# A contraction padded from 16 to 128 rows: spreading the gates over the experts' rows in a mixture of experts

### What is the reference?

```python
probs = jax.nn.softmax(flat @ router_w.T, axis=-1)
topk_probs, topk_idx = jax.lax.top_k(probs, 2)
topk_probs = topk_probs / (jnp.sum(topk_probs, axis=-1, keepdims=True) + 1e-09)
gates = jnp.einsum('nk,nke->ne', topk_probs, jax.nn.one_hot(topk_idx, 8))
h1 = jnp.einsum('nc,ehc->neh', flat, w1)
h3 = jnp.einsum('nc,ehc->neh', flat, w3)
h = jax.nn.silu(h1) * h3
y = jnp.einsum('neh,ech->nec', h, w2)
out = jnp.einsum('ne,nec->nc', gates, y)
```

### What was edited?

`owner`, its staging buffer and `gT` of the first mixture get 128 partitions in place of 16, and the copy of `gT` takes all 128 rows of the transposed blocks. Rows 16 to 127 of `gT` are the zeros that the blocks hold already; rows 16 to 127 of `owner` are made zero by a memset of its staging buffer on GpSimd, which the load of `owner` now waits for. The spread then contracts over 128 rows. The second mixture keeps 16.

```diff
@@ -798,9 +798,9 @@
 
 
 
-    def __init__(self, nc, buf, sem, ident, rank, ps_misc, top, bias=None):
+    def __init__(self, nc, buf, sem, ident, rank, ps_misc, top, bias=None, rows=2 * E8):
         self.nc, self.ident, self.rank, self.ps = nc, ident, rank, ps_misc
-        self.top, self.bias = top, bias
+        self.top, self.bias, self.rows = top, bias, rows
         wide = [P, GROUP, E8]
         self.logits, self.e, self.probs = buf("logits", wide), buf("expo", wide), buf("probs", wide)
         self.eq, self.oh, self.rest = buf("eq", wide), buf("one_hot", wide), buf("rest", wide)
@@ -809,7 +809,7 @@
         self.p1, self.p2, self.km = buf("p1", [P, GROUP]), buf("p2", [P, GROUP]), buf("kmax", [P, GROUP])
         self.logits_T = buf("logits_T", [P, GN])
         self.parts = buf("gate_parts", [P, GROUP, P], F32R)
-        self.gT = buf("gate_T", [2 * E8, 2, GN], F32R)
+        self.gT = buf("gate_T", [rows, 2, GN], F32R)
         self.chain = sem("gate_chain")
         self.zeroed = sem("gate_parts_zeroed")
         self.logits_made = sem("logits_made")
@@ -940,7 +940,7 @@
 
     def take(self, dve, g, b):
         dve.wait_ge(self.turned, g + 1)
-        self.nc.vector.tensor_copy(self.gT[:, b, :], self.ps[0:2 * E8, :]).then_inc(self.gT_ready, 1)
+        self.nc.vector.tensor_copy(self.gT[:, b, :], self.ps[0:self.rows, :]).then_inc(self.gT_ready, 1)
 
 
 def mix_silu(nc, norm, ins, ahead, ahead_landed, x_sb, ident, signals):
@@ -961,8 +961,9 @@
 
         wr, w1, w3, w2 = ([buf(name + part, shape, F32R) for part in ("_hi", "_lo")] for name, shape in
                           (("wr", [P, P]), ("w1", [P, PAD0]), ("w3", [P, PAD0]), ("w2", [P, CH0, C])))
-        owner = buf("owner", [2 * E8, PAD0], F32R)
-        w2_stage, owner_stage = buf("w2_stage", [P, CH0, C]), buf("owner_stage", [2 * E8, PAD0])
+        owner = buf("owner", [P, PAD0], F32R)
+        w2_stage, owner_stage = buf("w2_stage", [P, CH0, C]), buf("owner_stage", [P, PAD0])
+        owner_zeroed = sem("owner_zeroed")
         rank = buf("rank", [P, GROUP, E8])
         owner_landed, w2_landed = sem("owner_landed"), sem("w2_landed")
         split = Split(nc, sem, [(ahead[0], *wr, ahead_landed, 48), (ahead[1], *w1, ahead_landed, 48),
@@ -980,7 +981,7 @@
         ps_g = [psum(f"g_{i}") for i in range(2)]
         ps_y, ps_misc = psum("y"), psum("misc")
         norm.place(buf, ps_misc)
-        gates = Gates(nc, buf, sem, ident, rank, ps_misc, top=2)
+        gates = Gates(nc, buf, sem, ident, rank, ps_misc, top=2, rows=P)
         rank_landed = sem("rank_landed")
         h1_made = sem("h1_made")
         h3_made = sem("h3_made")
@@ -1007,7 +1008,8 @@
 
         @block.sync
         def _(sp):
-            sp.dma_start(every(owner_stage), ins["owner"]).then_inc(owner_landed, 16)
+            sp.wait_ge(owner_zeroed, 1)
+            sp.dma_start(owner_stage[0:2 * E8, :], ins["owner"]).then_inc(owner_landed, 16)
             sp.dma_start(every(w2_stage), ins["L0_ffn_w2"].rearrange("(h p) c -> p h c", p=P)).then_inc(w2_landed, 16)
             sp.dma_start(rank[:, :, :], ins["rank"]).then_inc(rank_landed, 16)
             signals.clear(sp)
@@ -1146,6 +1148,7 @@
                     if c == 3 and not last:
                         norm.root(pool, g + 1)
 
+            nc.gpsimd.memset(owner_stage[:, :], 0.0).then_inc(owner_zeroed, 1)
             split.lo(pool, W3)
             split.lo(pool, W2)
             groups(pool, step)
```

### What did one profiled run look like?

How to read it: one execution, slowest core, us unless ns; L and a number is a source line. 1 busy time by engine, 2 the same in 40 slices (tenths; PEclk the granted TensorE clock), 3 DMA queues, 4 the chain that set the end, 5 groups by cost and what they waited for, 6 DMA issues and landing times. The chain is left out here.

```text
span 1743.9 us, 22774 instructions
## 1 busy us (share of the span) xinstructions
PE 1422.7 (82%) x7963; PEld 1168.5 (67%) x7963; DVE 1257.6 (72%) x1991; ACT 804.4 (46%) x1065; POOL 854.1 (49%) x510
## 2 busy tenths in 40 slices
PE   5137878779879999999999982678787894999998
PEld 5137777679846666666666672568686893777776
DVE  4658798897766676676666549798989793566654
ACT  4356777765534444444444320345454564322230
POOL 1016767678754444444454410477777893221120
PEclk9658999899969999999999955899899996999999
DMA  9999999940000000000000040211110000000000
GB/s 293 289 280 291 287 280 292 291 133 1 13 26 1 1 1 1 1 1 0 0 1 1 1 157 1 85 44 54 37 49 25 1 2 1 7 7 7 12 6 13
DMA packets 119367, 130.35 MB, mean 75 GB/s; under 512 B 71168, under 2 KB 76176, under 8 KB 118992
## 3 DMA queue, kind: packets, MB, share of 16 engines
q1 hardware_dynamic: 119264, 129.04, 25.2%
HBM read 93.37 MB, written 18.87 MB: 64 GB/s over the span
## 5 line engine op out<-in xcount | busy, mean ns | idle before, releaser
L1144 POOL TENSOR_TENSOR mix_ag_lo<-mix_ag,mix_ag_hi 128x512 fp32r<-128x512 f32 x176 | 227.0, 1290 | 271.1 <-ACT mix_ag_hi L1105 270.7
L308 POOL TENSOR_TENSOR L0p<-L0p,L0adj 128x1024 f32<-128x1024 f32 x120 | 262.0, 2198 | 182.2 <-DVE L0p L507 182.2
L308 POOL TENSOR_TENSOR L1p<-L1p,L1adj 128x1024 f32<-128x1024 f32 x120 | 261.8, 2197 | 147.3 <-DVE L1p L507 147.3
L632 PE MATMUL L0o<-L0hrow,L0p 128*128 128x129 f32 x2048 | 257.7, 287 | 54.6 <-ACT L0p L375 54.5
L632 PE MATMUL L1o<-L1hrow,L1p 128*128 128x129 f32 x2048 | 251.8, 283 | 49.9 <-ACT L1p L375 49.9
L632 PEld LDWEIGHTS L0o<-L0hrow,L0p 128*128 128x128 f32 x2048 | 248.0, 201 | 63.6 <-ACT L0p L375 62.7
L632 PEld LDWEIGHTS L1o<-L1hrow,L1p 128*128 128x128 f32 x2048 | 241.5, 197 | 59.4 <-ACT L1p L375 59.1
L1172 DVE TENSOR_TENSOR mix_a<-mix_h,mix_s 128x512 f32<-128x512 f32 x176 | 121.6, 691 | 158.7 <-PE mix_g L1043 146.0
L375 ACT ACTIVATE L1p<-L1p,L1s 128x1024 f32<-128x1024 f32 x128 | 145.8, 1147 | 163.3 <-POOL L1p L308 155.3
L1112 ACT ACTIVATE mix_s<-mix_h 128x512 f32<-128x512 f32 x176 | 105.1, 597 | 233.4 <-PE mix_h L678 233.3
L375 ACT ACTIVATE L0p<-L0p,L0s 128x1024 f32<-128x1024 f32 x128 | 146.1, 1146 | 89.1 <-POOL L0p L308 83.3
(11 more groups left out here) (219 smaller groups left out, 2320.9 us busy)
## 6 DMA issues: line engine op xcount, KB each, us to landing
L0chunk<-in_adj SPq DMA_DIRECT2D x128, 512.0 KB, 6.3
adj_turned<-L0adj SPq DMA_DIRECT2D x32, 512.0 KB, 8.1
L1adj<-adj_turned SPq DMA_DIRECT2D x32, 512.0 KB, 3.3
L0ahead_w<-in_L_ffn_w SPq DMA_DIRECT2D x2, 1408.0 KB, 13.1
x_sb<-in_x SPq DMA_DIRECT2D x4, 512.0 KB, 4.8
out<-x_sb SPq DMA_DIRECT2D x8, 256.0 KB, 2.1
L1ahead_wd_a<-in_Wd_by_unit SPq DMA_DIRECT2D x1, 1024.0 KB, 7.8
L1ahead_wd_b<-in_Wd_by_unit SPq DMA_DIRECT2D x1, 1024.0 KB, 9.3
```

Source lines behind the costliest of these rows:

```text
L308: nc.gpsimd.tensor_tensor(slot, slot, edges(n), ALU.add).then_inc(pool_masked, 1)
L632: done = nc.tensor.matmul(out_at(r), p[:, n % RING, r * P:(r + 1) * P], hrow[:, t, :], start=False, stop=(t == TILES - 1 and r in (2, 5, 7)))
L1144: nc.gpsimd.tensor_tensor(ag_lo[:, i, :], ag[:, c % 2, :], ag_hi[:, i, :].bitcast(F32), ALU.subtract).then_inc(lo_done, 1)
```

### How long did it take before?

| what | before |
|---|---|
| time, median of 3 runs | 1729.94 us (1728.88 to 1738.63) |
| the profiled execution: its own time, its span | 1745.69 us, 1743.9 us |
| mean granted TensorE clock | 0.909 |
| TensorE matmul busy | 1422.7 us (82%) |
| TensorE weight load busy | 1168.5 us (67%) |
| VectorE busy | 1257.6 us (72%) |
| ScalarE busy | 804.4 us (46%) |
| GpSimd busy | 854.1 us (49%) |

### What was expected?

The prediction took TensorE to bound the first mixture. 69 us less 13 given back less 3 at the start made 53 us off, 1677 us predicted, between 1655 and 1705; faster by over 1% had 0.88.

### Did it help?

Change in run time: -2.7%.

| | before | after |
|---|---|---|
| median | 1730.34 us (4 runs, 1728.88 to 1738.63) | 1691.58 us (4 runs, 1689.33 to 1695.21) |
| ratio | | 0.9727, 95% interval 0.969 to 0.9765 |
| span of the profiled execution | 1743.9 us | 1689.1 us |

The account below looks back on a forecast made before the run.

Parts of the forecast that it names:

- an even pace of TensorE: First mixture, steps around the 16-row spread: at 0.233 us each a chunk takes 2.33 us; 0.39 us times 176 chunks, 69 us off.
- given back to VectorE: First mixture, chunks with bunched gate work: VectorE overruns at 2.33 us a chunk; 2 us for each of seven groups, 12 to 15 us.
- 3 us at the start: Mixture's start: owner's load waits for GpSimd's fill of zeros, the load of the ranks queues behind it; about 3 us lost.
- the rival that the slow steps come from the waits ahead of the adding matmul and from issue: First mixture, around the spread: not the change of rows; nothing gained, the later start stays, 1733 us; no chance of its own.

### Why was the prediction right on the cause and the sign, and off on two of its terms?

The prediction was 1677 us, from 69 us for an even pace of TensorE, less 13 us given back to VectorE, less 3 us at the start, with a range of 1655 to 1705 us. The time was 1691.58 us, ratio 0.9727 (0.969 to 0.9765).

**The main cause: alternating the number of contraction rows cost TensorE 0.4 us a chunk, and it is gone.** As forecast, the cost lay in going from 128 rows to 16 and back: ahead of the spread and behind it the weights weren't loaded under the matmul in front (0.37 us of waiting for nothing but issue at the spread), and the chunk of ten matmuls took 2.72 us. With 128 rows all steps are 0.23 us and the chunk takes 2.32 us; 0.4 us times 176 chunks is 70 us, the 69 of the forecast. Three findings single the switch out. With 64 rows, and all else as in the changed kernel, the chunk still took 2.72 us and the kernel 1738.78 us, 1.0022 of the kernel before (0.9993 to 1.0051); the waits and the order of issue are the same at 64 and at 128 rows, so the rival that the slow steps come from the waits ahead of the adding matmul and from issue, by which nothing would have been gained (1733 us), falls too. With each spread of 16 rows made twice the second one cost only an even 0.23 us, and the kernel 35 us, not the 110 us of a matmul that is slow by itself. And the second mixture of the kernel before has eight matmuls of 16 rows in a row; its weight loads:

```profile
1541.35 0.19 PEld L678 LDWEIGHTS mix_y<-mix_wd_b_hi,mix_H_lo 128*128 128x128 f32 x1
1541.91 0.18 PEld L1328 LDWEIGHTS mix_bias<-mix_bd_hi,mix_gate_T 16*128 16x128 f32 x1 [0.37 <-issue]
1542.02 0.18 PEld L1329 LDWEIGHTS mix_bias<-mix_bd_lo,mix_gate_T 16*128 16x128 f32 x1
1542.13 0.19 PEld L1328 LDWEIGHTS mix_bias<-mix_bd_hi,mix_gate_T 16*128 16x128 f32 x1
```

Only the first load of 16 rows waits 0.37 us; the others follow at 0.11 us. This row could have been read ahead of the result. The Trainium skill, TensorEngine Tiling (Array Packing), Key Properties, says that changing the tiling mode, not just the tile, drains TensorE. The traces agree: 0.4 us for there and back, at 16 rows and at 64. That the engine drains is the page's word; the traces show only the late loads and starts.

**The step that was mis-sized: what is given back.** Of the 70 us only 47.4 stay. That is the stretch from the first spread to the last with 64 rows, 494.7 us, against 447.3 with 128; the two kernels differ in that size alone, the clock rose early in both, and the medians of their runs, 1738.78 and 1691.58 us, lie 47.2 us apart. So 22.6 us are given back, not 13. The mechanism is the one forecast: VectorE's small operations for the gates are bunched in a few chunks of each group, and at the faster pace TensorE catches up with them. The size was wrong: the forecast took 2 us for each group, and by the starts of the spreads in these two traces the second to the seventh group give back 3.0 to 3.1 us each, and the last one, in which no next group's gates are worked, 0.3 us. One such place in the kernel after, first GpSimd and VectorE, then TensorE in the timeline:

```profile
885.38 1.30 POOL L1146 TENSOR_TENSOR mix_ag_lo<-mix_ag,mix_ag_hi 128x512 fp32r<-128x512 f32 x1 [2.23 <-ACT mix_ag_hi L1107]
...
885.67 1.05 DVE L884 TENSOR_TENSOR mix_one_hot<-mix_eq,mix_kmax 128x32 f32<-128x32 f32 x1
886.76 0.69 DVE L1175 TENSOR_TENSOR mix_a<-mix_h,mix_s 128x512 f32<-128x512 f32 x1
887.48 0.69 DVE L1178 TENSOR_TENSOR mix_ag<-mix_g,mix_a 128x512 f32<-128x512 f32 x1
```

```profile
886.90 0.40 PE L678 MATMUL mix_h<-mix_xT_hi,mix_w_lo 128*128 128x512 f32 x1
888.23 0.50 PE L676 MATMUL mix_h<-mix_xT_hi,mix_w_hi 128*128 128x512 f32 x1 [0.93 <-DVE mix_ag L1178]
888.57 0.39 PE L677 MATMUL mix_h<-mix_xT_lo,mix_w_hi 128*128 128x512 f32 x1
```

VectorE has no gap from the selection through its two products, and the h3 of a later chunk waits for the second product to free its buffer. The step takes 1.33 us in place of 0.23, and the one after it 0.34, since the waiting matmul's weights weren't loaded ahead either. The selection's last operation takes 1.05 us here in place of 0.19 and ends within 0.1 us of GpSimd's split above it. Two more operations of the same bunch do so too (1.18 and 1.31 us), so some 3 us of VectorE's time in a group go this way, in the kernel before as well. What moving them apart would bring wasn't tried.

By the starts of the spreads the 22.6 us can be placed. Summed over the eight groups, against 0.4 us saved at every chunk, the 19th to the 22nd of a group's 22 chunks give back 5.0, 8.6, 3.3 and 2.1 us, the first and the fourth 1.3 us each, and all others together 1.0 us. With the second selection and most of the weighing left out the stretch shortened by 16.0 us with 128 rows, but by 4.8 us with 16 rows: 11.2 us of the 22.6 are these operations. Between the two kernels without them, at 16 and at 128 rows, the 8.6 and the 3.3 us are down to 0.1 and 0.0. The rest stays: 5.0 us at the 19th chunk, where the h3 waits for VectorE's product behind the first selection, and 2.2 and 1.5 us at the 22nd and the first, around the next group's first spread, which waits for VectorE's copy of the gates. What holds the fourth chunk isn't shown.

The normalisation's bunch on VectorE is no part of it. One of its operations takes 716 ns in place of 420 at the faster pace (before and then after), but the sixth to the eighth chunks, in which it runs, give back 0.1 us in all.

```profile
L772 DVE TENSOR_SCALAR L0mix_xn<-x_sb,L0mix_mv,L0mix_rstd 128x128 f32 x16 | 5.8, 420 | 0.0
```

```profile
L772 DVE TENSOR_SCALAR L0mix_xn<-x_sb,L0mix_mv,L0mix_rstd 128x128 f32 x16 | 10.5, 716 | 0.0
```

**The step that failed: 3 us lost at the start.** Nothing was lost. From the first transposes of the mixture to the first spread it took 24.4 us before (475.65 to 500.02) and 24.4 us after (473.01 to 497.42), though the fill took 2.45 us and VectorE waited longer for the ranks (3.12 us in place of 1.42). In both traces the gates' chain hangs further on, on one VectorE operation that ends within 0.1 us of GpSimd's split of w2. Before and then after:

```profile
488.54 6.18 POOL L706 TENSOR_TENSOR mix_w_lo<-mix_w_stage,mix_w_hi 128x2816 fp32r<-128x2816 f32 x1
...
488.88 5.89 DVE L881 TENSOR_TENSOR mix_eq<-mix_probs,mix_p 128x32 f32<-128x32 f32 x1
```

```profile
486.58 6.21 POOL L706 TENSOR_TENSOR mix_w_lo<-mix_w_stage,mix_w_hi 128x2816 fp32r<-128x2816 f32 x1 [0.64 <-ACT mix_w_hi L694]
...
486.92 5.92 DVE L884 TENSOR_TENSOR mix_one_hot<-mix_eq,mix_kmax 128x32 f32<-128x32 f32 x1
```

Counted from the first transposes the held operation ends at 19.1 us before and at 19.8 us after. But after it is an operation three further on in the chain, so that only 4.6 us are left from its end to the first spread, in place of 5.3: the wait hid the later ranks, and the 0.7 us came back behind it. The Trainium skill, SBUF — State Buffer, Summary: rules for kernel authors, says of such a pair that where a VectorE instruction has two inputs in SBUF and a GpSimd instruction reads SBUF, the second to issue is blocked until the first has finished. The traces agree: 5.9 us for an operation that takes 0.19 us elsewhere, and both times GpSimd's had started first.

**The base.** The forecast took 53 us off a median of three runs, 1729.94 us. In 19 more runs the kernel before had a median of 1739.7 us, and 47.4 us off that is 1692.3, beside the 1691.58 measured. Of the 14.6 us between forecast and result 5.6 are the gain (53 forecast, 47.4 in the traces), and the other 9 are the base. Within the gain two errors work against each other, 9.6 us too little given back and 3 us too much lost at the start; that it came out within 6 us is in part luck. Why the executions of the kernel before differ by up to 21 us wasn't found. Part of where they differ shows in stages that no edit touched: from the first to the last operation of line 507 the second attention layer took 333.6 us in both traces of the kernel before, but 331.1 us in that of the kernel with 16 rows and only the best expert chosen. The late rise of the clock in the first mixture seems worth another 4.9 us, against the trace with 64 rows.

### What carries over to other kernels?

Look for matmuls with few contraction rows between full ones: where the weight load of the one and of its successor starts with its own matmul and not under the one ahead, padding with zero rows to the full 128 cost nothing per step here and saved the two late loads; padding to 64 gave nothing. Where such matmuls stand together, as in the second mixture, the price is paid once for the row of them. Size the give-back by the busiest few chunks of the engine behind, not by its mean load: VectorE was busy 36 of 50 us, and yet four of the 22 chunks of each group took back 19 of the 70 us.

### What did the runs show of the hardware?

The granted clock's rise at the start of the mixture came at different times. Windows of the kernel before, of the kernel after and of the kernel with 64 rows (stretch, length, busy us of TensorE's matmul, its weight load, VectorE, ScalarE, GpSimd, then the granted clock):

```profile
510.00:515.00 5.00, 5.00 (x11) 3.20 (x11) 2.63 (x11) 1.10 (x2) 2.44 (x3) 0.50 0.00 0
```

```profile
505.00:510.00 5.00, 5.00 (x23) 4.01 (x22) 4.74 (x13) 2.30 (x4) 3.23 (x4) 1.00 0.00 0
```

```profile
505.00:510.00 5.00, 5.00 (x20) 3.49 (x20) 4.65 (x11) 1.89 (x5) 3.55 (x4) 1.00 0.00 0
```

In both traces of the kernel before the clock stayed at the lower of its two levels (1.2 GHz) some 17 us past the first spread, with TensorE busy all the time; after and with 64 rows it was at the upper level (2.4 GHz) from about 5 us past it on. With 64 rows the steps are those of 16 rows, so the early rise is no effect of the even pace. The stretch with 64 rows is 4.9 us shorter than that of the kernel before (494.7 against 499.6), at the same steps, and the difference lies in the first group of nodes (60.5 us from its first spread to the next group's against 65.7; the later groups agree within 0.2 us); I put this down to the clock, so that 4.9 of the 52.3 us between the first two traces wouldn't be the change's.
